# A Mamba layer and two attention layers: side work of the recurrence moved between engines, and a reordered prologue

### What does this kernel compute?

```python
h = _layernorm(x) * (1 + ca) + sa                 # sa, ca, ga ... = silu(c) @ wmod
u, res = split(h @ W_in)                          # 256 channels each
u = silu(causal depthwise conv of 4 taps(u) + conv_b)
delta_r, Bm, Cm = split(u @ W_x, [64, 64 + 16])
delta = softplus(delta_r @ W_dt + b_dt)
deltaA = exp(einsum('bld,dn->bldn', delta, -exp(A_log)))
deltaB_u = einsum('bld,bln,bld->bldn', delta, Bm, u)
# scan over l for each of 16 states n: h = deltaA * h + deltaB_u ; y = sum_n h * C
y = (y + u * D) * silu(res)
x = x + ga * (y @ W_out)
h = _layernorm(x) * (1 + cb) + sb
x = x + gb * two_layers_of_local_attention_and_ffn(h)   # wqkv, w1 ... per layer
```

### What does the change do?

- Convolution: the copy of `u` from PSUM to SBUF (`ub`) is gone. ScalarE makes the last tap from PSUM, and VectorE adds the other three from PSUM in shifted ranges. For pair 0 the `res` projection has banks of its own.
- Second pair: the modulation after each layer norm goes from VectorE to ScalarE; two of the three steps of the B/C split and `du` go from VectorE to Pool; some steps move to later states.
- Prologue: three small loads are issued from ScalarE's queue, `wmod` is loaded in two pieces, the layer norm of the first half goes ahead of the second, VectorE takes part of softplus, and ScalarE and VectorE no longer wait for the late loads; the rotary tables are made by Pool after state 0.
- Weights: the high part of `wqkv` layer 0 goes from VectorE to ScalarE in state 12 of pair 0, the others to states 13 and 15 and to state 1 of pair 1; Pool makes all low parts within states 3, 5, 7 and 9 of pair 1.

```diff
+            (wmod[:, 2 * DIM:], a["wmod"][:, 2 * DIM:]),       (in WLOADS)
...
-            sp.dma_start(ident[:, :], a["c_ident"]).then_inc(s_ident, 16)
-            sp.dma_start(cond[:, :], a["c"]).then_inc(s_cond, 16)
             load_x(0, 0, slice(0, 2))
             load_x(0, 1, slice(2, 4))
-            sp.dma_start(center[:, :], a["c_center"]).then_inc(s_center, 16)
-            sp.dma_start(wmod[:, :], a["wmod"]).then_inc(s_wmod, 16)
+            sp.dma_start(wmod[:, 0:2 * DIM], a["wmod"][:, 0:2 * DIM]).then_inc(s_wmod, 16)
...
+            def head_split(f, h):                                (Pool)
+                c = cols_of(f, h)
+                pool.wait_ge(rest_done[h], f + 1)
+                pool.tensor_copy(parts[f][64:96, c], rest[:, c]).then_inc(mid_done[h], 1)
+                pool.wait_ge(mid_done[h], f + 1)
+                pool.tensor_tensor(parts[f][32:64, c], rest[:, c], parts[f][64:96, c],
+                                   ALU.subtract).then_inc(split_done[h], 1)
+            def head_du(f, h):                                   (Pool)
...
+                pool.tensor_tensor(du[f][:, :, c], delta[f][:, :, c], us[f][:, :, c],
+                                   ALU.mult).then_inc(du_done[h], 1)
+            def make_tables():                                   (Pool)
+                half = DH // 2
+                pool.wait_ge(s_late, ALL_LATE)
+                for layer in range(DEPTH):
...
                     if head and n == 10:
+                        pool.wait_ge(hc_done, g)
+                        head_split(pair + 1, 1)
+                        pool.wait_ge(split_done[1], pair + 2)
+                    if head and n == 11:
                         head_delta(pair + 1, 1, 0)
-                    if head and n == 11:
+                    if head and n == 12:
                         head_delta(pair + 1, 1, 1)
                     pool.wait_ge(scan_done, g + 1)
                     pool.wait_ge(cs_done, g + 1)
+                    if pair == 0 and n == 1:
+                        make_tables()
...
+                    if head and n == 13:
+                        head_du(pair + 1, 1)
+                    if pair == LAST and n in LOW_PARTS:
+                        high_count, low = LOW_PARTS[n]
+                        pool.wait_ge(s_hi, high_count)
+                        low_part(*low).then_inc(s_lo, 1)
...
-            LOW_PARTS = {0: (3, (w1_whole, w1, 0)), 1: (1, (wqkv_whole, wqkv, 1)), 3: (5, (w1_whole, w1, 1))}
+            LOW_PARTS = {3: (1, (wqkv_whole, wqkv, 0)), 5: (4, (w1_whole, w1, 0)),
+                         7: (4, (wqkv_whole, wqkv, 1)), 9: (6, (w1_whole, w1, 1))}
...
+            act.dma_start(ident[:, :], a["c_ident"]).then_inc(s_ident, 16)
+            act.dma_start(center[:, :], a["c_center"]).then_inc(s_center, 16)
+            act.dma_start(cond[:, :], a["c"]).then_inc(s_cond, 16)
...
+            def head_modulate(f, h):                             (ScalarE; tail_modulate likewise)
+                act.wait_ge(hn_done[h], f + 1)
+                for j in range(2):
+                    c = slice(j * SEQ, (j + 1) * SEQ)
+                    last = act.activation(h_mod[:, c], h_mod[:, c], ACT.Identity,
+                                          scale=mod[:, 1, f * 2 + j:f * 2 + j + 1],
+                                          bias=mod[:, 0, f * 2 + j:f * 2 + j + 1])
+                last.then_inc(h_done[h], 1)
...
-                    act.activation(ub[:, k, seqs_of(f, h), TAPS - 1:], seqs(head_banks(f, h)[k][:, cols_of(f, h)]),
-                                   ACT.Copy).then_inc(ub_done[h], 1)
...
-                    act.activation(cv[:, k, seqs_of(f, h), :], ub[:, k, seqs_of(f, h), 0:SEQ], ACT.Identity,
-                                   scale=conv_w[:, k, 0:1], bias=conv_b[:, k:k + 1]).then_inc(cv0_done[h], 1)
+                    act.activation(cv[:, k, seqs_of(f, h), :], seqs(head_banks(f, h)[k][:, cols_of(f, h)]), ACT.Identity,
+                                   scale=conv_w[:, k, TAPS - 1:TAPS], bias=conv_b[:, k:k + 1]).then_inc(cv0_done[h], 1)
...
+                    if head and n == 4:
+                        head_modulate(pair + 1, 1)
...
-                    if head and n == 7:
+                    if head and n == 8:
+                        act.preload_act_table_set("silu_and_others")
                         head_gate(pair + 1, 1)
                         head_silu(pair + 1, 1)
                         act.preload_act_table_set("natural_log_exp_and_others")
...
+                    if pair == 0 and n == 12:
+                        act.wait_ge(s_wqkv, 16)
+                        high_part(wqkv_whole, wqkv, 0)
+                    if pair == 0 and n == 13:
+                        act.wait_ge(s_late, ALL_LATE)
                         high_part(wqkv_whole, wqkv, 1)
-                    if pair == 0 and n == 12:
+                    if pair == 0 and n == 15:
                         high_part(w1_whole, w1, 0)
-                    if pair == 0 and n == 13:
+                    if pair == LAST and n == 1:
                         high_part(w1_whole, w1, 1)
...
-            act.wait_ge(s_late, ALL_LATE)
             act.wait_ge(s_set_dve, SET_DVE)
...
-                dve.scalar_tensor_tensor(cv[:, k, at, :], ub[:, k, at, tap:tap + SEQ], conv_w[:, k, tap:tap + 1],
-                                         cv[:, k, at, :], ALU.mult, ALU.add
-                                         ).then_inc((cv_done if tap == TAPS - 1 else conv_step)[h][k], 1)
+                tap = TAPS - 1 - back
+                rows = cv[:, k, at, back:]
+                u = seqs(head_banks(f, h)[k][:, cols_of(f, h)])[:, :, 0:SEQ - back]
+                dve.scalar_tensor_tensor(rows, u, conv_w[:, k, tap:tap + 1], rows, ALU.mult, ALU.add
+                                         ).then_inc((cv_done if back == TAPS - 1 else conv_step)[h][k], 1)
...
+            def head_positive(h):                                (VectorE, pair 0 only)
...
+                    if h == 0:
+                        dve.tensor_scalar(sp_abs[:, k, c], bank[:, c], b_dt[:, k:k + 1], 0.0, ALU.add, ALU.min)
+                    dve.tensor_scalar(delta[0][:, k, c], bank[:, c], b_dt[:, k:k + 1], 0.0, ALU.add,
+                                      ALU.max).then_inc(pos_done[h], 1)
...
-            dve.wait_ge(s_wqkv, 16)
-            dve.tensor_copy(wqkv[0][:, 0, :], wqkv_whole[0][:, :]).then_inc(s_made, 1)
...
-            dve.tensor_tensor(wqkv[1][:, 0, :], wqkv_whole[0][:, :], wqkv[0][:, 0, :].bitcast(FP32),
-                              ALU.subtract).then_inc(s_made, 1)
...
-            dve.wait_ge(s_late, ALL_LATE)
-            for layer in range(DEPTH):
...
-                head_du(0, layer)
+            for h in range(2):
+                head_du(0, h)
+                dve.wait_ge(sr_done[h], 2)
...
-                    if head and n == 6:
+                    if head and n == 7:
                         head_res(pair + 1, 1)
...
             head_transpose(0, 1)
+            pe.wait_ge(s_set_pool, 1)
+            head_var(0, 0)
+            head_center(0, 1)
             pe.wait_ge(s_set_dve, 3)
             pe.wait_ge(s_wmod, 16)
             mod_rows(range(0, 2), psum[3])
-            head_center(0, 1)
-            pe.wait_ge(s_set_pool, 1)
-            for h in range(2):
-                head_var(0, h)
+            head_var(0, 1)
```

More of the change, by code:

```diff
@@ L283, in block_kernel @@
         (xT_done, xs_done, cen_done, sq_done, var_done, ln_done, rstd_done, hn_done, h_done,
-         u_done, ub_done, res_done, sr_done, cv0_done, us_done, xdbl_done, dr_done,
+         u_done, res_done, sr_done, cv0_done, us_done, xdbl_done, dr_done,
          hi_done, rest_done, mid_done, split_done, dt_done, abs_done, exp_done, spl_done, pos_done,
          delta_done, du_done) = [[sem(f"first_{n}"), sem(n)] for n in (
-             "xT xs cen sq var ln rstd hn h u ub res sr cv0 us xdbl dr hi rest mid split dt abs "
+             "xT xs cen sq var ln rstd hn h u res sr cv0 us xdbl dr hi rest mid split dt abs "
              "exp spl pos delta du").split()]
@@ L372, in head_banks, with res_banks @@
             return psum[6:8] if (pair, half) == (0, 1) else psum[0:2]
+        def res_banks(pair):
+            return psum[2:4] if pair == 0 else psum[0:2]
         def tail_banks(pair):
@@ L421, in _ @@
             for k in range(2):
-                pool.memset(dA[k][:, :, :, 0:1], 0.0)
-            pool.memset(ub[:, :, :, 0:TAPS - 1], 0.0).then_inc(s_set_pool, 1)
+                last = pool.memset(dA[k][:, :, :, 0:1], 0.0)
+            last.then_inc(s_set_pool, 1)
             pool.dma_start(mask[:, :, :], a["c_mask"].rearrange("p (t m) -> p t m", t=2)).then_inc(s_cast, 16)
@@ L446, in tail_gate, with make_tables @@
                 pool.tensor_tensor(z[:, :, :], z[:, :, :], sr[e][:, :, :], ALU.mult).then_inc(z_done, 1)
+            def make_tables():
+                half = DH // 2
+                pool.wait_ge(s_late, ALL_LATE)
```

(109 more changed lines are left out.)

50 lines of the change are left out of this document (29 added, 21 removed).

### What did one profiled run look like?

One profiled execution on the slowest core, in us unless ns is written; L12 is line 12 of the kernel. 1 busy time (PEld: TensorE's weight loads), 2 busy tenths in 40 slices (PEclk: granted clock), 3 DMA queues, 4 the chain that ended last, 5 costly groups with the idle time before them and its releaser, 6 DMA issues.

```text
span 405.6 us, 5950 instructions; the slowest of 8 cores (401.2 to 405.6 us)
## 1 busy us (share of the span) xinstructions
PE 333.1 (82%) x1889; PEld 225.2 (56%) x1889; DVE 322.7 (80%) x517; ACT 259.7 (64%) x520; POOL 187.9 (46%) x222
## 2 busy tenths in 40 slices
PE   3851975769658793868979989999999999999966
PEld 2621322225213331434558778887888888787845
DVE  3488999998999999996586978879797896874722
ACT  2796564876644463424655777877879687787743
POOL 3022645456667666574283654727364281532000
PEclk9995596996997989886968999999999999999996
DMA  6770000000000000000000000000000000000000
GB/s 139 178 200 2 2 0 0 0 1 0 0 2 0 1 1 0 0 0 0 2 0 2 3 0 2 0 2 2 2 0 2 0 2 2 15 2 14 2 13 14
DMA packets 10189, 6.14 MB, mean 15 GB/s; under 512 B 4801, under 2 KB 9263, under 8 KB 10159
## 3 DMA queue, kind: packets, MB, share of 16 engines
q1 hardware_dynamic: 10015, 5.70, 5.9%
q0 software_dynamic: 144, 0.07, 0.2%
HBM read 5.31 MB, written 0.52 MB: 14 GB/s over the span
## 4 chain that ended last, share of the span: by engine, by line
PE 48%; DVE 28%; issue 8%; SPq 7%; ACT 5%; POOL 2%; DMA 0%; POOLq 0%; DVEq 0%; ACTq 0%
DVE hst L998 13%; PE bank L1486 13%; PE dbu L1525 8%; DVE dbu L992 6%; SPq L402 5%; PE bank L1563 4%; PE bank L1559 4%; PE bank L1438 3%; ACT dA L594 3%; PE bank L1624 3%; PE bank L1601 3%; PE bank L1671 2%; PE bank L1605 2%; DVE cv L963 2%; PE bank L1553 2%
## 5 line engine op out<-in xcount | busy, mean ns | idle before, releaser
L465 POOL TENSOR_TENSOR hst<-hst,cs 128x1024 f32<-128x1024 f32 x32 | 77.1, 2410 | 59.4 <-DVE hst L998 54.6
L998 DVE TENSOR_TENSOR_SCAN hst<-dA,dbu 128x1024 f32<-128x1024 f32 x32 | 73.1, 2286 | 1.4 <-ACT dA L594 0.3
L1438 PE MATMUL bank<-hst,ident 128*128 128x512 f32 x128 | 69.7, 676 | 3.0 <-DVE z L1018 3.0
L1486 PE MATMUL bank<-wqkv,hT 128*128 128x512 f32 x144 | 51.1, 468 | 6.1 <-DVE rot_b L1105 6.1
L798 ACT ACTIVATE pr<-bank,nb,rn 128x128 f32<-128x128 f32 x128 | 48.6, 479 | 3.9 <-DVE nb L1132 3.8
L1413 PE MATMUL bank<-parts,sel 96*128 96x512 bf16 x32 | 14.0, 436 | 41.8 <-DVE dbu L992 41.6
L594 ACT ACTIVATE dA<-delta,a_neg 128x510 f32<-128x510 f32 x64 | 42.4, 710 | 7.2 <-DVE hst L998 5.7
L1438 PEld LDWEIGHTS bank<-hst,ident 128*128 128x128 f32 x128 | 28.0, 221 | 32.6 <-issue 26.3
L599 ACT ACTIVATE cs<-bank 128x512 f32<-128x512 f32 x32 | 19.0, 594 | 42.0 <-PE bank L1416 29.7
L992 DVE TENSOR_TENSOR dbu<-du,bank 128x1024 f32<-128x1024 f32 x32 | 39.3, 1227 | 4.7 <-PE bank L1413 2.5
L509 POOL TENSOR_TENSOR rot_a<-rot_a,rot_b 128x512 f32<-128x512 f32 x32 | 40.5, 1278 | 4.9 <-DVE rot_b L1105 4.2
(11 more groups left out here) (176 smaller groups left out, 722.9 us busy)
## 6 DMA issues: line engine op xcount, KB each, us to landing
wqkv_whole<-in_wqkv SPq DMA_DIRECT2D x2, 768.0 KB, 7.1
w_whole<-in_w SPq DMA_DIRECT2D x2, 341.0 KB
wo<-in_wo SPq DMA_DIRECT2D x1, 512.0 KB
out<-so SPq DMA_DIRECT2D x4, 128.0 KB, 1.8
wmod<-in_wmod SPq DMA_DIRECT2D x1, 384.0 KB, 6.2
xin<-in_x SPq DMA_DIRECT2D x2, 128.0 KB, 4.0
w_in<-in_W_in SPq DMA_DIRECT2D x1, 256.0 KB, 6.6
xin<-in_x SPq DMA_DIRECT2D x1, 256.0 KB, 7.7
```

Of the source, the lines that this page charges most:

```text
L465: pool.tensor_tensor(tile, tile, cs[n % 2][:, :].unsqueeze(1).broadcast_to([128, HALVES, TOK]), ALU.mult).then_inc(hc_done, 1)
L998: dve.tensor_tensor_scan(hst[n % RING][:, :, :].rearrange("p k s -> p (k s)"), dA[n % 2][:, :, :, :].rearrange("p k b s -> p (k b s)"), db ...
L1438: last = pe.matmul(yp[k][:, :], ident[:, :], hst[n % RING][:, k, :], start=(n == 0), stop=(n == STATE - 1))
L1486: last = pe.matmul(out, left[i], right[j], start=start and n == 0, stop=stop and n + 1 == len(pairs))
```

### What were the times without the change?

| what | value |
|---|---|
| time, median of 3 runs | 408.32 us (406.89 to 409.52) |
| profiled execution: its own time | 407.39 us |
| span of its slowest core | 405.6 us (cores 401.2 to 405.6) |
| PE busy | 333.1 us, 82% |
| DVE busy | 322.7 us, 80% |
| ACT busy | 259.7 us, 64% |
| POOL busy | 187.9 us, 46% |
| first product `dbu` of the recurrence starts | 35.51 us |
| last scan of the recurrence starts | 173.18 us |
| 230.0 to 405.6 us: PE busy | 166.63 of 175.6 us, granted clock 0.98 |

### What was predicted before the run?

VectorE was taken to bound the kernel up to about 177 us. Recurrence 11.5 us (13 less 1.5 of waits), prologue 7 and attention at most 0.5 sum to 19 us: 408.3 to 389.5 us, range 384 to 397.

### Faster or slower?

New time over old: 0.9729, so faster.

The changed kernel takes 396.98 us (median of three executions) against 408.05 us; a fourth (423.63 us) ran in a slower state, in which the cores of one die show a granted clock of 0.83 to 0.84 against 0.91 to 0.92 on the other, and is left out. The ratio is 0.9729 with a 95% interval of 0.9671 to 0.9787. The kernel is faster by 2.7%, 11 us, where 19 us were forecast, and ends at the upper edge of the range, 0.02 us inside it.

A forecast was written before the change was run, and what follows sets the result against it.

The forecast's parts named there:

- the prologue: Span before the first product of the recurrence: it would start at 28.5 us, 7 us earlier.
- the tail's modulation: End of the second recurrence: modulation moved from VectorE to ScalarE, taking 2.3 us off VectorE.
- the new waits of the first recurrence: ScalarE must fit gate, silu and softplus between steps no longer stretched: 1.5 us lost.
- the attention part: After 230 us, TensorE's at 95% busy: gains half a microsecond at most.
- a PSUM operand halves the convolution: Recurrence: three convolution steps fall from 4.49 to 2.1 us reading PSUM; both halves save about 4.5 us.
- The side work moved to other engines: First pair's recurrence: modulation 2.3 us to ScalarE, split about 2.6 us and du about 1.1 us to Pool.
- the wait for the late loads: Prologue: table products waited 2.0 us for the last late load before du; that goes.
- Sharing softplus with VectorE: Prologue: softplus split between ScalarE and VectorE, one of the gains behind the earlier first product; no size of its own.
- The feared way to a slower kernel: Recurrence: Pool becomes the chain, its some 19 us delaying dA, plus 6 us from ScalarE: about 414 us; chance of slower 0.02.

### Why the direction was right and the size too large

The forecast was 389.5 us, 384 to 397, and 396.98 us were measured. That the range held is a matter of 0.02 us: 11 of the 19 us came, and of the four terms of the sum the prologue (7 us) and the tail's modulation (2.3 us) failed, the new waits of the first recurrence were taken at half their size, and the attention part gave more than it was allowed.

**The main cause of the gain** is the first recurrence, the 16 states of the first pair: 7.2 of the 8.8 us by which the mean span of the cores fell. There VectorE's side work stands between the scans, and the change took it away. Two runs show the parts. With the convolution of the second pair put back to SBUF operands alone, the kernel took 401.1 us and this stage 3.7 us more; with the modulation, the split and du put back on VectorE alone it took 401.9 us and the stage 4.1 us more. Together that is 7.8 us, about the whole 7.2 us.

**That a PSUM operand halves the convolution was right.** The forecast took it from two other PSUM steps, at 2.1 us for three. Three steps over 510 columns took 4.49 us from SBUF and 2.28 us from PSUM while Pool was multiplying; Pool's product beside them took 2.77 and 2.36 us. It isn't PSUM as such: in the prologue, where Pool was idle, twelve steps took 4.84 us from SBUF and 4.77 us from PSUM. What is saved is the hold-up by Pool. The Trainium skill, page "SBUF — State Buffer", section "Who interferes with whom", says that VectorE shares one pair of SBUF ports with GpSimd, and that a VectorE instruction with two SBUF inputs contends with a GpSimd instruction that reads SBUF, while one with at most one SBUF input, outside the two-port modes, does not. The trace agrees: 4.49 against 2.28 us.

**The side work moved to other engines was worth two thirds of its size.** The forecast took 6 us of it and 4.5 us of convolution off VectorE in the first recurrence, and 1.5 us for new waits: 9 us. Put back on VectorE the side work is 6.2 us and makes the stage 4.1 us longer; with the 4.2 us of convolution some 10.4 us were taken off, and 7.2 us were gained, so the new waits cost about 3.2 us, twice the term. On the slowest core they are 0.96 us for the layer norm's rstd, 1.71 us at state 9 and 0.85 us before the second pair. The one for rstd is 0.95 to 0.98 us on every core. Those for what TensorE makes go with its granted clock, as far as one execution shows. Between 64 and 80 us it was 0.72 on the slowest core and 0.99 to 1.00 on three others, which waited at most 0.15 us at state 9. Between 90 and 104 us it was 0.76 on six cores, which waited 1.4 to 2.4 us at state 15, and 0.88 on two, which waited 0.69 us and not at all; that wait is not new, the kernel before has 1.66 us of it at state 13.

**The step that failed is the prologue: 7 us forecast, 1.0 us found.** The forecast let the first product of the recurrence start at 28.5 us. It added up what was removed (the wait for the late loads, the table products, the copy, the weight parts) and didn't follow the new order to its end. The lead was there, 2.9 us on the slowest cores when ScalarE began the convolution. It was lost in ScalarE's queue: the gates (silu of res) stand ahead of the first half's silu and now wait for all of the res projection (2.41 us idle; 0.7 to 2.4 us on the eight cores), and the first copy of the x_dbl product (TensorE's product of u with `W_x`) stands ahead of the second silu and waits 1.24 us for that product. TensorE, kept waiting meanwhile (busy 1.13 of the 2 us from 20 us on, 0.52 of the next 2), had its clock granted at 0.50 (the lower level, 1.2 GHz) from 22 us on, where before it was 1.00 (2.4 GHz) until 28 us, and its second x_dbl took 2.02 instead of 1.10 us. So the softplus chain ended 1.4 us later than before (its last step at 34.06 against 32.64 us on the slowest cores), and that ate most of the 2.0 us won at the late loads. With nothing but the silu put ahead of the gates and the copies of x_dbl behind both silus, the first product came 4.1 us earlier, at 30.0 us, and the kernel took 394.3 us.

Sharing softplus with VectorE, a gain in the forecast, has a price of its own that no run took away. VectorE runs the first half's softplus ahead of the second half's split step, whose input is there at 26.3 us and which starts at 29.32 us; TensorE's last dt projection, which softplus needs, waits for it (1.42 us, and 2.39 us with the silu moved). That is where to look for the remaining 1.5 us to the 28.5 us forecast; it wasn't tried.

**The second step that failed is the second recurrence: 2.3 us forecast for the modulation of the tail, 0.7 us lost.** The modulation did leave VectorE, but its duration had been Pool's, not its own: two steps of 128x256 took 2.34 us beside Pool's product, while one took 0.41 us in the prologue with Pool idle. Once it was gone, the next step of VectorE, the copy of xf into the shifted operand of the first attention item, ran into Pool's product instead. On the slowest cores, Pool's product and VectorE's copy before and after:

```profile
157.11 2.35 POOL L465 TENSOR_TENSOR hst<-hst,cs 128x1024 f32<-128x1024 f32 x1 [1.08 <-issue]
...
160.34 0.29 DVE L1080 TENSOR_SCALAR hT<-xf 64x255 fp32r<-64x255 f32 x1
```

```profile
157.57 2.34 POOL L506 TENSOR_TENSOR hst<-hst,cs 128x1024 f32<-128x1024 f32 x1 [1.31 <-DVE hst L1091]
...
157.68 2.38 DVE L1173 TENSOR_SCALAR hT<-xf 64x255 fp32r<-64x255 f32 x1
```

Before, the copy stood behind the modulation and took 0.29 us; now it begins 0.1 us after Pool's product and ends 0.15 us after it, on every core in 2.38 us. The same section of the Trainium skill says that `tensor_scalar` can enter a two-port mode and that then whichever starts first keeps the shared pair for the whole instruction; the trace agrees (2.38 us against 0.29 us). Moving these copies to ScalarE alone gave 1.4 us in the stage and no time that could be measured (397.3 us), because a second wait stood behind the first: Pool makes the low part of the first attention item's operand after state 13 instead of 11, so TensorE's query product and ScalarE's squares of it came late, and dA, the decay that the last state's scan needs, stands behind them on ScalarE (2.90 us of wait at the last scan). With those squares behind that dA as well, the second recurrence fell to 61.1 us, 4.0 us less than with the change as it is, and the kernel took 392.9 us. So both holds are shown.

**The feared way to a slower kernel did not come.** The forecast's rival was that Pool, with some 19 us more work, becomes the chain. Its busy time rose by 11.2 us, it was busy 50.1 of 65.2 us in the second recurrence, and on the slowest core no wait of VectorE in the recurrence is put down to Pool. Where its lag showed was in the copies it held up and in the operand it made late.

**Not settled:** the attention part, for which half a microsecond was allowed, is 1.4 us shorter in the mean, with cores between 223.9 and 228.3 us in one execution. It is shorter in the five experiments too (225.7 to 227.1 us against 228.7 us before), so it isn't one odd execution. Whether the low weight parts gone from it do that, or the granted clock, wasn't tried.

### What carries over to other kernels?

Value work taken off the serial engine by the time it holds up, not by its duration: an instruction whose time is a wait for another engine's instruction can hand that wait to the next one of its kind. When a prologue is shortened, follow each in-order queue to the stage's last instruction, with every wait in it: activations that wait for a late product, ahead of ones that are ready, gave away 4 us here. And after each wait removed, look for the second one behind it; here two had to go together.

### What was not expected of the hardware?

The granted clock differed between the cores of one execution of the same program, and the times with it: between 35 and 102 us it was 0.77 to 0.81 on three cores, whose first recurrence took 68.5 to 68.7 us, and 0.83 to 0.88 on five, where it took 65.6 to 67.3 us. In the prologue, feeding TensorE's second x_dbl 2.4 us earlier (21.11 against 23.50 us) went with a mean granted clock of 0.93 instead of 0.65 in 20 to 26 us, so that part of what a reordering gives is paid in shorter matmuls, 1.10 instead of 2.02 us for the same four.
